# RWKV time mix with routed experts on one core: constants in the order of their use, and the last chunk's closing in halves

### What does this kernel compute?

```python
xx = shifted(x) - x
m = tanh((x + xx * time_maa_x) @ w1)           # 4 groups of 32
xw, xk, xv, xr = x + xx * (time_maa_n + m_n @ w2_n)
r, k, v = xr @ W_r, xk @ W_k, xv @ W_v         # 16 heads of 16
w = exp(-exp(time_decay + tanh(xw @ dw1) @ dw2))
S = w_t * S + k_t v_t ;  y_t = r_t (S_before + u * k_t v_t)
x1 = layernorm(x + (layernorm(y) * ln_g + ln_b) @ W_o)
```

### Which lines change?

Three things.

At the start, the loads of w1, of time_maa_x and of w2 go out first behind x, with a semaphore `s_early` of their own, and the other 16 follow. `keep_now` for chunk 0 is set right after the first clearings. VectorE prepares w1 and w2 when the early loads are there, then clears `y_tok` and copies `pick_v`. TensorE turns the rows of chunk 0 as soon as they and the identity (`IDENT_AT`) are there. The reordering of W_v and of W_o and `sum_own` move into stage A of chunk 0: TensorE's two matmuls behind the hidden layer, into `vb` and `pc`, VectorE's part (`late_constants`) ahead of its first mix. The waits of TensorE and ScalarE for constants move to the step that needs them.

At the end, stage C of chunk 15 is replaced by functions `last_c`. They use two banks of `pa`, one for each half of the chunk's rows, so that a step of the second half doesn't wait for the first half's drain; both layernorms take their statistics, and the rows, on VectorE; every step has its own wait for each half; VectorE and not POOL computes the places; and x1 is stored in two transfers.

At the head of the experts, SyncE waits for both loads of expert 0's rows before it goes on to b2.

```diff
 sp:
             sp.dma_start(x_tok[:], x_rows[0:TC, :].rearrange("(q p) c -> p q c", p=P)).then_inc(x_loaded, 16)
+            sp.dma_start(w2_raw, maa_w2.rearrange("f d c -> (f d) c")).then_inc(s_early, 16)
 tensor:
-            pe.wait_ge(s_const, N_CONST)
-            pe.wait_ge(s_w, 16 * len(loads))
+            pe.wait_ge(pool_const, IDENT_AT)
...
+                if s == AT["hid"]:
+                    pe.wait_ge(w1_set, NH + 1)
+                if s == AT["hid"] + 1:
+                    pe.wait_ge(s_const, N_CONST)
+                    pe.wait_ge(s_w, 16 * len(loads))
+                    for half, bank in enumerate((vb[:, 0, 0, :], pc)):
+                        pe.matmul(bank[:, 0:C + 2], to_jh[:], wo_raw[:, half, 0:C + 2], start=True, stop=True
+                                  ).then_inc(wo_ordered, 1)
+                if s == AT["mw0"]:
+                    pe.wait_ge(w2_set, 2 * MIX)
...
 scalar:
+            act.dma_start(w1_sb[:], maa_w1.rearrange("(h p) n -> p h n", p=P)).then_inc(s_early, 16)
+            act.dma_start(mu_x[:], per_chan(maa_x[0, 0]), allow_slow_non_contiguous=True).then_inc(s_early, 16)
             for to, of in loads[1::2]:
                 act.dma_start(to, of, allow_slow_non_contiguous=True).then_inc(s_w, 16)
-            act.wait_ge(s_w, 16 * len(loads))
-            act.wait_ge(wo_kept, 3 * NH)
-            act.wait_ge(s_const, N_CONST)
+            act.wait_ge(s_const, 1)
 vector, last_c:
+                for k in range(2):
+                    dve.wait_ge(half_turned, k + 1)
+                    measure(turned, k, 0)
+                for k in range(2):
+                    normalize(lambda t: y_tok[:, t, :], turned, k, 0)
+                dve.wait_ge(res_loaded, stage_value(i, 16, 16))
+                wait_from(dve, x1_stored, stage_value(i, 16, 0))
+                wait_from(dve, scattered, stage_value(i, 16 * 2 * TPC, 0))
+                for k in range(2):
+                    dve.wait_ge(half_mixed, k + 1)
+                    dve.tensor_tensor(x1[:, 2 * k:2 * k + 2, :], pa[:, k, :].rearrange("p (t c) -> p t c", t=2),
+                                      x_res[:, 2 * k:2 * k + 2, :], ALU.add).then_inc(half_added, 1)
+                    dve.wait_ge(half_added, k + 1)
+                    measure(lambda t: x1[:, t, :], k, 1)
+                for k in range(2):
+                    normalize(lambda t: x1[:, t, :], lambda t: x1[:, t, :], k, 1)
...
 experts, sync:
                 wait_from(sp, y_kept, stage_value(e, TILES, -TILES))
+                if isinstance(e, int) and e == 0:
+
+                    sp.wait_ge(x_loaded[0], 32)
                 sp.dma_start(b2_sb[:, par], b2[bass.ds(e, 1)].rearrange("e c -> (e c)").partition_broadcast(P)
```

More of the change, by code:

```diff
@@ L235, in time_mix @@
         s_w = sem("s_w")
+        s_early = sem("s_early")
+        keep_made = sem("keep_made")
+        w2_cleared = sem("w2_cleared")
         wv_ordered = sem("wv_ordered")
@@ L338, in time_mix @@
         N_CONST_POOL = 1
-        N_CONST = N_CONST_POOL + 6 + NCHUNK // CPB
+        N_CONST = N_CONST_POOL + 5
+        IDENT_AT, PICK_AT = 4, 8
         def pa_of(name):
@@ L426, in chunks, with first_constants @@
             body(NCHUNK - 1, 1, False, True)
-            for s in range(SLOTS + 1):
-                stage_c(NCHUNK - 1, 1, s)
+            tail(NCHUNK - 1, 1)
         @block.tensor
         def _(pe):
-            pe.wait_ge(s_const, N_CONST)
-            pe.wait_ge(s_w, 16 * len(loads))
[L436 to L444, removed]
+            pe.wait_ge(pool_const, IDENT_AT)
+            def first_constants(s):
+                if s == AT["hid"]:
[8 more added lines that the diff above has]
+                    pe.wait_ge(w2_set, 2 * MIX)
+                if s == AT["V0"]:
+                    pe.wait_ge(wv_ordered, 1)
+                if s == AT["B0"]:
+                    pe.wait_ge(own_set, NH)
+                if s == SLOTS - 1:
+                    pe.wait_ge(wo_kept, 3 * NH)
+                    pe.wait_ge(pick_set, 1)
             def a_fill(i, name):
@@ L459, in stage_a @@
                         last.then_inc(a_full, 1)
+                if isinstance(i, int) and i == 0:
+                    first_constants(s)
                 if s == AT["hid"]:
@@ L629, in _ @@
         def _(dve):
-            nc.vector.memset(zeros, 0.0).then_inc(s_zero, 1)
+            nc.vector.memset(keep[:], 1.0).then_inc(keep_made, 1)
+            nc.vector.memset(xT[:], 0.0).then_inc(s_const, 1)
+            dve.wait_ge(keep_made, 1)
+            for b in range(NCHUNK // CPB):
+                nc.vector.memset(keep[:, b * CPB:b * CPB + 1], 0.0).then_inc(keep_made, 1)
+            dve.wait_ge(keep_made, 1 + NCHUNK // CPB)
+            dve.tensor_scalar(keep_now[:, 0:1], keep[:, 0:1], 1.0, None, ALU.mult).then_inc(keep_set, 1)
@@ L638, in _ @@
[L638 to L647, removed]
@@ L648, in _ @@
[L648 to L657 removed]
+            nc.vector.memset(w2_sb[:].bitcast(F32), 0.0).then_inc(w2_cleared, 1)
@@ L854, in stage_a @@
                         act.activation(xT[:, h, 1:TC + 1], pa_of(f"x{h}"), ACT.Copy).then_inc(drained_sem(f"x{h}"), 1)
+                if isinstance(i, int) and i == 0 and s == AT["mv0"]:
+                    act.wait_ge(s_w, 16 * len(loads))
+                    act.wait_ge(s_const, N_CONST)
                 if s == AT["hid"]:
```

253 lines of the change are left out of this document (220 added, 33 removed).

### What did one profiled run look like?

One profiled execution on the slowest core, in us unless ns is written; L12 is line 12 of the kernel. 1 busy time (PEld: TensorE's weight loads), 2 busy tenths in 40 slices (PEclk: granted clock), 3 DMA queues, 4 the chain that ended last, 5 costly groups with the idle time before them and its releaser, 6 DMA issues. The chain is left out here.

```text
span 2313.5 us, 30790 instructions
## 1 busy us (share of the span) xinstructions
PE 1918.6 (83%) x9894; PEld 1327.6 (57%) x9894; DVE 1806.9 (78%) x3029; ACT 1097.8 (47%) x2143; POOL 1378.8 (60%) x954
## 2 busy tenths in 40 slices
PE   5887888787877878788865399999999999999980
PEld 2333343343433433333322299999999999999980
DVE  2899999999999999999995266666666666666655
ACT  2244554445444554445443255555555555555546
POOL 4667787777877887778874134444444444454440
PEclk9899999999999999999976599999999999999995
DMA  6832111121112111211110245554545545455537
GB/s 168 220 88 64 51 42 53 49 63 30 55 45 61 41 45 37 61 49 37 41 52 30 85 96 123 122 122 121 122 121 122 124 121 122 120 123 120 122 60 291
DMA packets 160569, 209.27 MB, mean 90 GB/s; under 512 B 12796, under 2 KB 136096, under 8 KB 160480
## 3 DMA queue, kind: packets, MB, share of 16 engines
q1 hardware_dynamic: 106544, 143.09, 21.1%
q0 software_dynamic: 28672, 34.78, 8.8%
q10 hardware_dynamic: 25264, 30.33, 4.9%
HBM read 118.65 MB, written 75.53 MB: 84 GB/s over the span
## 5 line engine op out<-in xcount | busy, mean ns | idle before, releaser
L801 DVE TENSOR_TENSOR_SCAN S<-wT,S,vb 128x512 f32<-128x512 f32 x512 | 624.9, 1262 | 0.0
L1075 POOL TENSOR_TENSOR prod<-S,rT 128x2048 f32<-128x2048 f32 x128 | 536.6, 4200 | 136.4 <-DVE S L801 135.8
L1294 PE MATMUL up<-x_parts,w_parts 128*128 128x308 f32 x3072 | 463.8, 307 | 1.5 <-DVE x_parts L1407 1.5
L1309 PE MATMUL down<-w_parts,h_parts 128*128 128x512 f32 (+1 forms) x1280 | 452.2, 396 | 0.0
L1294 PEld LDWEIGHTS up<-x_parts,w_parts 128*128 128x128 f32 x3072 | 438.9, 189 | 4.1 <-issue 1.8
L1369 POOL TENSOR_TENSOR ye<-ye,weight 128x256 f32<-128x256 f32 (+1 forms) x160 | 197.6, 1235 | 380.7 <-DVE ye L1463 380.7
L1347 ACT ACTIVATE h_full<-up,b_now 128x616 f32<-128x616 f32 x256 | 198.5, 776 | 420.8 <-PE up L1294 420.0
L1377 POOL DMA_INDIRECT sums<-ye,sum_at x160 | 283.8, 1773 | 146.5 <-POOL ye L1369 136.9
L1450 DVE TENSOR_TENSOR h_parts<-h_full,h_parts 128x616 fp32r<-128x616 f32 x256 | 206.7, 807 | 193.4 <-ACT h_parts L1347 193.2
L1312 PE MATMUL down<-w_parts,h_parts 128*128 128x256 f32 (+1 forms) x1280 | 357.3, 279 | 0.0
L794 DVE TENSOR_TENSOR vb<-vb,kT 128x512 f32<-128x512 f32 x512 | 327.9, 686 | 26.3 <-PE vb L575 26.2
(11 more groups left out here) (180 smaller groups left out, 2669.7 us busy)
## 6 DMA issues: line engine op xcount, KB each, us to landing
w_raw<-in_L_ffn_w_dram SPq DMA_DIRECT2D x64, 1024.0 KB, 8.8
expert_in_rows<-y_tok ACTq DMA_DIRECT2D x30, 652.5 KB, 9.2
xe<-expert_in_rows SPq DMA_DIRECT2D x32, 522.0 KB
v_stack<-v_parts SPq DMA_DIRECT2D x64, 256.0 KB, 4.5
x_tok<-in_L_attn_x_dram SPq DMA_DIRECT2D x16, 512.0 KB, 3.8
x_res<-in_L_attn_x_dram SPq DMA_DIRECT2D x16, 512.0 KB, 3.8
sums<-x_row SPq DMA_DIRECT2D x16, 512.0 KB, 2.9
rows<-sums SPq DMA_DIRECT2D x16, 512.0 KB, 6.8
```

What stands on the lines that cost most here:

```text
L801: dve.tensor_tensor_scan(line[:, 1:TC + 1], wT[:, par, half, :], vb[:, p % 2, g, :], line[:, 0:1], ALU.mult, ALU.add).then_inc(scanned, 1)
L1075: pool.tensor_tensor(prod[:, q % 2], S[:, q % RING, :, 0:TC], rT[:, par, half, None, :].to_broadcast([P, QUAD, TC]), ALU.mult).then_inc(pr ...
L1294: last = pe.matmul(up[:, f % 2, half, 0:HC], w1_parts[:, par, wp, k, f * P:(f + 1) * P], x_parts[:, par, xp, k, half * HC:(half + 1) * HC] ...
L1309: pe.matmul(down[0:m, (par * TILES + t) % 2, :, :], h_parts[:, 0, f, t * P:t * P + m], w2_parts[:, par, :, f, :], start=f == 0, stop=False)
```

### How long did it take before?

| | us |
|---|---|
| median of 3 runs | 2318.22 (2316.73 to 2318.42) |
| the profiled execution | 2315.27 |
| its span | 2313.5 |
| start, stage A of chunk 0 | 0 to 61.5 |
| recurrence of all chunks | 61.5 to 1254.8 |
| closing of the last chunk | 1254.8 to 1312 |
| experts and last layernorm | 1312 to the end |

### What did the forecast say?

Chains of single steps bound the start and closing, VectorE the recurrence, TensorE the experts. Start -10.9, closing -15.5 and head +2.0 give -24.4 us, so 2318.22 becomes 2294, range 2286 to 2303.

### What happened to the run time?

The edit saved 1.0% of the run time.

The changed kernel takes 2293.55 us (median of 4 runs, 2291.95 to 2295.14) against 2317.47 for the kernel before beside it: ratio 0.9899, 95% interval 0.9887 to 0.9912, so 23.9 us less. The forecast was 2294. Of all executions in this document one was slow, 2379.95 us for the kernel with rows divided into 96 and 7 and without the wait, and it is left out of the numbers. The profiled execution has a span of 2290.2 (2313.5 before).

A forecast was written before the change was run, and what follows sets the result against it.

The forecast's parts named there:

- Start, (1): Start of the kernel: the three early loads, issued by about 1.3, land at about 6.0 us.
- Start, (2) and (3): Start, on VectorE: w1's preparation takes 1.0, to 7.0 us, then the splits of w2 3.1, to 10.1.
- Start, (4) and (5): Start: y_tok cleared at 11.0, x's second conversion done and hidden matmul starting at 12.3, first mix at 22.3; gain 10.9 us.
- Closing, (a) to (e): Last chunk in halves: turning and normalising y, scaling, W_o and sums, logits and gate, choosing and placing; closing gains 15.5 us.
- W_o at 3.78 a half: Closing, (c): W_o takes 3.78 us per half without the drain between, ending at 1264.7 and 1268.4.
- forty small waits: Closing: VectorE meets some forty more small waits, for which 0.6 us is taken off the 16.1 us gain.
- Head: Experts' head: SyncE's new wait loses 2.0 us, bounds 0 and 5, as one engine alone moves the 103-row load.
- I take 1.7 for all: Experts' head: transfers queued behind the wait, W2 and the rows of expert 1, slide by 1.7 us.
- The wait pays: Rival, experts' head: bytes and not one engine set the landing, so -3 in place of +2 us, 2289; chance 0.12.
- Closing gives half: Rival, closing: fetch gaps of 3 us lie on the chain, so it gives 7 us, total 2302; chance 0.13.
- late loads: Rival, start: early tables land with the rest at 11.6, mix 5.6 us later, total 2300; chance 0.10.
- slower by the clock: Rival, recurrence: moved start puts TensorE's low clock on awaited matmuls, 29 us or 2.2 per chunk; chance 0.02.

### Why was the prediction right, and where it was not?

- **Bound and place of the gain: right.** Both chains gave what was cut from them, and the recurrence took nothing back: from the first mix to y_sum's last copy 0.9 us were gained, with no cause that a run shows.
- **Start, (1): right.** Early tables at 5.95, forecast 6.0.
- **Start, (2) and (3): mis-sized.** "w1's preparation ... I take 1.0" measured 2.2 (5.95 to 8.18), and "the splits of w2 ... 3.1" measured 3.9 (8.18 to 12.07). I took durations from a stretch in which GpSimd was done with its constants, and moved the steps to where it is not. The run with GpSimd held back shows 0.48 and 1.23 again for the products and the casts. Together this is the 2.0 us by which the clearing of y_tok is late; of the splits' 0.8 the casts are 0.5, and 0.28 is a gap ahead of the clearing ("issue" in its row) that stays with GpSimd held back.
- **Start, (4) and (5): right** in what follows what: clearing, filling transfer, conversion, hidden matmul at 14.48, 1.5 us behind the clearing's end (forecast 1.3). From there to the mix 9.5 against 10.0. In all the term is 1.6 too large, inside its bounds.
- **Closing, (a) to (e): right.** Counted from y_sum's copy: W_o starts at 6.9 (forecast 6.8), first sum at 13.5 (13.4) and by the scatter's landing, second sum 15.3 (15.3), second logits 23.9 (23.8), first scatter 28.3 (28.8). Two steps came right without their own terms being right. "W_o at 3.78 a half" measured 5.28 for both halves, since the clock rose on the way (granted 0.56 over the first 3.6 us, 1.00 over the last 1.7); it doesn't show, because the scatter's landing held the first sum and VectorE's own work the second. And the second logits are held by VectorE's choosing of the first half and not by the gate. The 0.6 us for forty small waits were not spent; the gap of 3.2 us did not come a second time. The term was 1.2 too small.
- **Head: sign and mechanism right, size low.** "I take 1.7 for all": W2 slid by 3.4, and the third group by 2.7. In the old order some 107 to 375 GB/s flowed beside the single engine's tail, and that is what the wait gives up: it is released only at 8.6 us, and W2 lands 6.5 us after its issue. The clock's share, which I had inside 2.0, is a separate 1.55 us, paid in the kernel with the wait alone and not in the changed one. One reading of the earlier trace rows is inexact: "and then 21" is the rate of the later pair of loads; behind 1322 the row of the head has 23 to 25, and expert 0's rows had landed by then. The theory doesn't hang on it, the runs with 96 and 7 rows carry it.
- **Rivals.** "The wait pays" is out by four runs. "Closing gives half", "late loads" and "slower by the clock" did not occur.
- The end sum, -23.3 on the trace against -24.4, is in part luck: the start's 1.6 and the experts' 1.5 too little were set off against 1.2 in the closing and 0.9 in the recurrence.

Open: what POOL does in the 3.2 us behind the first scatter of chunk 14. It is there in all twelve kernels, 3.16 to 3.29 us, and no run was made for it. The prediction calls it a fetch gap, and that is not shown: in the kernel before no transfer of the queues of kind `instruction` falls between 1252.9 and 1257.3, where the gap is, in the changed kernel one of 0.02 MB falls into it, and the gap is as long; with rows of its own for the last chunk the first sum no longer hangs on it.

### What carries over to other kernels?

A step's duration depends on its neighbours: before moving one, see what ran beside it at the old place, and what will at the new one, GpSimd beside VectorE first of all. A transfer that is slow by its own shape is not helped by an empty queue: divide its rows (103 into 96 and 7 brought the landing 4.3 us forward), and let everything else flow beside it. And follow a chain through the queues of transfers too; a filling transfer queued ahead of a conversion had put a clearing that nobody needed early on the path of the whole start, 4.1 us.

### What did the runs show of the hardware?

- VectorE and GpSimd hold each other up at short f32 work in SBUF: a 128x128 product took 1.43 us in place of 0.38 beside a select, and two selects took 2.00 beside VectorE's difference and 0.88 beside its products and casts.
- The idle time ahead of a group does not by itself say whether TensorE's clock falls in it. Behind 2.14 to 2.17 us of idleness the same eight products took 3.67, 5.37, 6.54 or 6.59 us (granted clock 1.00, 0.68, 0.56 and 0.55), and three of these times (3.67, 6.54, 6.59) are of kernels with the same code up to there; at the experts' head a group took 3.66 after 2.86 us, 5.19 after 3.38. One such fall thus cost 1.5 to 2.9 us in the group itself, of which chunk 0 gave back 1.6 us in the changed kernel. Each kernel has one trace, so none of them shows how the fall is spread over executions of one kernel.
- Between the first mix and y_sum's last copy, where all have the same code, the twelve kernels took 1217.4 to 1221.5 us.
- The loads that the first expert waits for, three when its rows are divided into 96 and 7, landed at 4.45 us with b2, W2 and the next expert's rows issued behind them, and at 4.42 without.
